# Attention scores as 64-row matmul pairs in one batch, with queries and keys of two heads on 128 rows

## The diff under test

Queries and keys of a pair are stored as they come from the projection, two heads on 128 rows, in a high and a low tile. Each score tile of 128 queries and one head is then three products over 64 rows (high x high, high x low, low x high) in place of two over 128 rows; the two heads alternate, one on the rows 0 to 63 and one on 64 to 127. All eighteen products of a step stand in one batch after block 3 of the queries, over the banks 0 to 5 (4 and 5 being those of the value products). Each projection is evacuated by one instruction per engine instead of two, and the doubling of the queries is gone. The softmax takes the tiles in the order 0, 2, 4, 1, 3, 5, and the sum of value halves moves ahead of it. In the last pair the output projections are put in another order around the scores. Blank lines are left out below.

```diff
@@ -44,7 +44,7 @@
 TILES = WO_TILE + KT
 LAST_TILES = TILES - RING
-SCORE_PLACES = (3, 4, 5)
+SCORE_PLACE = 3
 TRANSPOSES_FROM, VALUES_FROM = 2, 5
 LEAD = 2
@@ -79,10 +79,9 @@
-        q_high, k_parts = h_hi[:, V0:V0 + 4, :], h_lo[:, V0:V0 + 4, :]
-
-        q_more = sb("q_more", [P, 2, N], F32R)
-        q_low = (h_hi[:, V0 + 7, :], h_lo[:, V0 + 7, :]), (q_more[:, 0, :], q_more[:, 1, :])
+
+        q_hi, k_hi = h_hi[:, V0:V0 + 2, :], h_hi[:, V0 + 2:V0 + 4, :]
+        q_lo, k_lo = h_lo[:, V0:V0 + 2, :], h_lo[:, V0 + 2:V0 + 4, :]
         pt_hi, pt_lo = h_hi[:, V0 + 4:V0 + 7, :], h_lo[:, V0 + 4:V0 + 7, :]
         w_raw = sb("w_raw", [P, RING, F], F32)
         w_hi, w_lo = sb("w_hi", [P, RING, F], F32R), sb("w_lo", [P, RING, F], F32R)
@@ -144,12 +143,14 @@
         acc = bank[6:8]
         layer_acc = bank[4:8]
-        score_bank = [bank[i] for i in (0, 1, 2, 3, 0, 1)]
+        score_bank = bank[0:6]
+
+        ROW_TILES = (0, 2, 4, 1, 3, 5)
         def pt_bank(a, g):
             if isinstance(a, int) and a == PAIRS - 1:
                 return bank[(2, 3)[g % 2]]
-            return bank[(0, 2, 3)[g % 3]]
+            return bank[(0, 2, 1)[g % 3]]
         out_bank = [bank[i] for i in (4, 5)]
@@ -176,11 +177,10 @@
         biv_loaded, bo_loaded = sem("biv_loaded"), sem("bo_loaded")
         x_hi_done, x_lo_done = sem("x_hi_done"), sem("x_lo_done")
         w_hi_done, w_lo_dve, w_lo_pool = sem("w_hi_done"), sem("w_lo_dve"), sem("w_lo_pool")
-        q_doubled = sem("q_doubled")
         first_half_loaded = [sem(f"first_half_loaded{t}") for t in range(FIRST_TILES)]
         first_half_hi, first_half_lo = sem("first_half_hi"), sem("first_half_lo")
         tile_done = sem("tile_done")
-        acc_hi, half_hi = sem("acc_hi"), sem("half_hi")
+        acc_hi, pair_hi = sem("acc_hi"), sem("pair_hi")
         acc_free = sem("acc_free")
         consts = sem("consts")
         consts_dve = sem("consts_dve")
@@ -454,16 +454,8 @@
             def evacuate(t, u, slot, which):
                 act.wait_ge(tile_done, t + 1)
-                for h in range(2):
-                    here = slice(h * D, (h + 1) * D)
-                    nc.scalar.activation((q_high, k_parts)[which][here, 2 * slot + h, :], acc[which][here, 0:N],
-                                         ACT.Identity, bias=bcol[here, ds(u, 1)]).then_inc(half_hi, 1)
-
-            def double(par, h):
-
-                here, there = slice(h * D, (h + 1) * D), slice((1 - h) * D, (2 - h) * D)
-                nc.scalar.activation(q_high[there, 2 * par + h, :], q_high[here, 2 * par + h, :].bitcast(F32),
-                                     ACT.Copy).then_inc(q_doubled, 1)
+                nc.scalar.activation((q_hi, k_hi)[which][:, slot, :], acc[which][:, 0:N],
+                                     ACT.Identity, bias=bcol[:, ds(u, 1)]).then_inc(pair_hi, 1)
             def att_half_out(a, h):
@@ -482,10 +474,11 @@
             def v_high(a, par):
                 nc.scalar.activation(v_slots(par, EVEN_HIGH, ODD_HIGH), v_pair(a), ACT.Copy).then_inc(vp_hi_done, 1)
-            def exps(a, tiles=range(2 * NT)):
-                for i in tiles:
-
-                    act.wait_ge(masked, 2 * NT * a + (i + 1))
+            def exps(a, places=range(2 * NT)):
+                for place in places:
+                    i = ROW_TILES[place]
+
+                    act.wait_ge(masked, 2 * NT * a + (place + 1))
                     nc.scalar.activation(probs[:, i, :], probs[:, i, :], ACT.Exp, bias=neg_max[:, i:i + 1],
                                          scale=-1.0, accum_out=row_sum[:, i:i + 1]).then_inc(exp_done, 1)
@@ -511,20 +504,16 @@
                     if isinstance(j, int) and a == 0:
                         act.wait_ge(v2_ready, 2 * NT)
-                    v_high(a, 1 - par)
                     if not (isinstance(j, int) and j < 2):
                         att_half_out(a - 1, 1)
+                    v_high(a, 1 - par)
                     exps(a, range(0, 5))
                     split(t + LEAD + 1, s0 + 1, raws)
                     exps(a, range(5, 6))
                     pt_high(a, (0, 1))
                 evacuate(t, L1_TILES + 2 * j, par, 0)
-
-                act.wait_ge(half_hi, 4 * j + 2)
-                for h in range(2):
-                    if attend:
-                        pt_high(a, (2 + h,))
-                    double(par, h)
+                if attend:
+                    pt_high(a, (2, 3))
                 if not (isinstance(j, int) and j < 2):
                     att_high(a - 1)
                 if attend:
@@ -544,10 +533,10 @@
             a = PAIRS - 1
+            att_half_out(a - 1, 1)
             split(WO_TILE + 2, 2, (WO_TILE + 2) // RING + 1)
             split(WO_TILE + 3, 3, (WO_TILE + 3) // RING + 1)
             v_high(a, 1)
-            att_half_out(a - 1, 1)
             exps(a)
             act.wait_ge(tile_done, WO_TILE)
@@ -741,21 +730,13 @@
                     nc.vector.tensor_tensor(v2[:, n, h * HALF:(h + 1) * HALF], bank[2 * n + h][:, :],
                                             row[:, h * HALF:(h + 1) * HALF], ALU.add).then_inc(v2_ready, 1)
-            for slot in range(2):
-                for h in range(2):
-                    nc.vector.memset(q_low[slot][h][(1 - h) * D:(2 - h) * D, :].bitcast(F32), 0.0)
-
             def evacuate_pair(u, slot, which):
-                for h in range(2):
-                    dve.wait_ge(half_hi, 2 * (u - L1_TILES) + (h + 1))
-                    here, there = slice(h * D, (h + 1) * D), slice((1 - h) * D, (2 - h) * D)
-                    low = k_parts[there, 2 * slot + h, :] if which else q_low[slot][h][here, :]
-                    ins = nc.vector.scalar_tensor_tensor(
-                        out=low, in0=acc[which][here, 0:N], scalar=bcol[here, ds(u, 1)],
-                        in1=(q_high, k_parts)[which][here, 2 * slot + h, :].bitcast(F32),
-                        op0=ALU.add, op1=ALU.subtract)
-                ins.then_inc(acc_free, 1)
+                dve.wait_ge(pair_hi, (u - L1_TILES) + 1)
+                nc.vector.scalar_tensor_tensor(
+                    out=(q_lo, k_lo)[which][:, slot, :], in0=acc[which][:, 0:N], scalar=bcol[:, ds(u, 1)],
+                    in1=(q_hi, k_hi)[which][:, slot, :].bitcast(F32),
+                    op0=ALU.add, op1=ALU.subtract).then_inc(acc_free, 1)
             def add_halves(a, h):
@@ -767,8 +748,8 @@
                 nc.vector.tensor_tensor(att_sum[here, :], out_bank[h][here, 0:N], att_half[here, :], ALU.add)\
                     .then_inc(sum_done, 1)
-            def mask_scores(a, i):
-
+            def mask_scores(a, place):
+                i = ROW_TILES[place]
                 dve.wait_ge(scores_ready, 2 * NT * a + (i + 1))
                 dve.sem_inc(scores_seen, 1)
@@ -777,9 +758,10 @@
                                                scale=-SCALE, scalar=3.0e38, op0=ALU.add, op1=ALU.min,
                                                accum_out=neg_max[:, i:i + 1]).then_inc(masked, 1)
-            def normalise(a, tiles):
-
-                dve.wait_ge(exp_done, 2 * NT * a + (tiles[-1] + 1))
+            def normalise(a, places):
+
+                dve.wait_ge(exp_done, 2 * NT * a + (places[-1] + 1))
+                tiles = [ROW_TILES[place] for place in places]
                 cols = slice(tiles[0], tiles[-1] + 1, 2)
                 then_settle(nc.vector.reciprocal(row_inv[:, cols], row_sum[:, cols]))
                 for i in tiles:
@@ -804,20 +786,18 @@
                     dve.wait_ge(res_ready, NT)
                 else:
                     dve.wait_ge(pt_ready, 2 * NT * a)
-                last = u is None
-                for i in range(6 if last else 5):
-                    mask_scores(a, i)
-
-                normalise(a, (0, 2))
-                normalise(a, (4,))
-                if not last:
-                    mask_scores(a, 5)
-                normalise(a, (1, 3))
+                if not (isinstance(a, int) and a == 0):
+                    add_halves(a - 1, 1)
+                for place in range(4):
+                    mask_scores(a, place)
+                normalise(a, (0, 1))
+                mask_scores(a, 4)
+                normalise(a, (2,))
+                mask_scores(a, 5)
+                normalise(a, (3, 4))
                 pt_low(a, (0,))
                 normalise(a, (5,))
                 pt_low(a, (1,))
-                if not (isinstance(a, int) and a == 0):
-                    add_halves(a - 1, 1)
                 pt_low(a, (2,))
                 if u is not None:
                     evacuate_pair(u, par, 0)
@@ -953,23 +933,19 @@
                             last[1].then_inc(v2_acc, 1)
                 last[1].then_inc(tile_done, 1)
-            def scores(a, par, b):
-                q = slice(b * P, (b + 1) * P)
-                if b == 0:
-
-                    pe.wait_ge(q_doubled, 2 * a + 2)
-                if b == 2:
-
-                    pe.wait_ge(masked, 2 * NT * a + 2)
-
```

(43 more changed lines are left out.)

## The program it belongs to

```python
N = 384; H = 16; D = 64                     # x is (384, 1024), all weights (1024, 1024)
q = x @ wq.T + bq
k = x @ wk.T + bk
v = x @ wv.T + bv
q2 = (q @ wiq.T + biq).reshape(N, H, D).transpose(1, 0, 2)
k2 = (k @ wik.T + bik).reshape(N, H, D).transpose(1, 0, 2)
v2 = (v @ wiv.T + biv).reshape(N, H, D).transpose(1, 0, 2)
mask = _build_mask(edge_index, edge_type, edge_type_weights, x.dtype)
scores = jnp.einsum('hnd,hmd->hnm', q2, k2) / np.sqrt(D) + mask[None]
attn = jax.nn.softmax(scores, axis=-1)
out = jnp.einsum('hnm,hmd->hnd', attn, v2).transpose(1, 0, 2).reshape(N, 1024)
return _layernorm(x + (out @ wo.T + bo), axis=-1)
```

## The kernel as it stood

| | before |
|---|---|
| median of 3 runs | 297.7 us (297.44 to 297.91) |
| profiled execution, its own time | 297.57 us |
| its span | 295.8 us |
| TensorE matmuls busy | 289.2 us, 98% of the span, 1640 instructions |
| VectorE busy | 200.8 us, 68% |
| ScalarE busy | 175.9 us, 59% |
| GpSimd busy | 141.3 us, 48% |
| mean granted TensorE clock | 0.995 |
| chain that ended last | TensorE 96%, VectorE 1%, ScalarE 1% |

### One profiled run, no edit

The page is one execution under the profiler, slowest core; times in us unless marked ns, Lnnn a source line. Parts: engine busy times, 40 slices in busy tenths (PEclk is TensorE's granted clock), DMA queues, the critical chain, the costliest instruction groups (busy, mean ns, idle before and its releaser), DMA issues.

```text
span 295.8 us, 5260 instructions
## 1 busy us (share of the span) xinstructions
PE 289.2 (98%) x1640; PEld 274.3 (93%) x1640; DVE 200.8 (68%) x494; ACT 175.9 (59%) x331; POOL 141.3 (48%) x124
## 2 busy tenths in 40 slices
PE   8999999999999999999999999999999999999992
PEld 8999999999999998888999999999999998888882
DVE  4879977667766774204468798888888888833184
ACT  4863234433443352421298999999999999934432
POOL 2000635545555552659955354636372727845600
PEclk9999999999999999999999999999999999999998
DMA  7979556443662438826211303121222222410013
GB/s 220 377 237 334 190 190 191 139 156 131 213 214 91 131 135 334 306 73 196 97 38 63 115 16 129 48 94 54 88 70 71 71 71 71 161 55 0 2 71 142
DMA packets 14318, 39.83 MB, mean 135 GB/s; under 512 B 3200, under 2 KB 4832, under 8 KB 14176
## 3 DMA queue, kind: packets, MB, share of 16 engines
q1 hardware_dynamic: 12192, 38.38, 37.6%
q0 software_dynamic: 1680, 0.62, 1.1%
q10 hardware_dynamic: 432, 0.66, 0.8%
HBM read 37.44 MB, written 2.21 MB: 134 GB/s over the span
## 4 chain that ended last, share of the span: by engine, by line
PE 96%; DVE 1%; ACT 1%; issue 0%
PE bank L900 21%; PE bank L891 19%; PE bank L893 19%; PE bank L892 19%; PE bank L998 6%; PE bank L981 5%; PE bank L967 3%; PE bank L971 3%; PE bank L909 2%; DVE h_lo L793 0%; ACT h_hi L499 0%; ACT res L576 0%; ACT h_hi L394 0%; DVE att_sum L767 0%; DVE stats L865 0%
## 5 line engine op out<-in xcount | busy, mean ns | idle before, releaser
L337 POOL DMA_INDIRECT mask_cells<-cell_value,cell x48 | 53.6, 1117 | 75.1 <-DMA mask_cells<-cell_value,cell 31.3
L308 POOL TENSOR_TENSOR w_lo<-w_raw,w_hi 128x1024 fp32r<-128x1024 f32 x20 | 47.6, 2405 | 42.9 <-DVE probs L786 38.8
L891 PE MATMUL bank<-x_hi,w_hi 128*128 128x384 f32 x192 | 64.3, 335 | 0.0
L893 PE MATMUL bank<-x_hi,w_lo 128*128 128x384 f32 x192 | 64.1, 334 | 0.0
L892 PE MATMUL bank<-x_lo,w_hi 128*128 128x384 f32 x192 | 64.1, 334 | 0.0
L394 ACT ACTIVATE w_hi<-w_raw 128x1024 fp32r<-128x1024 f32 x50 | 52.4, 1054 | 19.3 <-PE bank L900 13.6
L440 ACT ACTIVATE h_hi<-bank,bcol 128x384 f32 (+1 forms) x24 | 14.0, 581 | 57.0 <-PE bank L893 57.0
L891 PE MATMUL bank<-h_hi,w_hi 128*128 128x384 f32 x128 | 46.4, 362 | 0.0
L603 DVE TENSOR_TENSOR w_lo<-w_raw,w_hi 128x1024 fp32r<-128x1024 f32 x30 | 36.6, 1223 | 12.5 <-ACT w_hi L394 10.2
L893 PE MATMUL bank<-h_hi,w_lo 128*128 128x384 f32 x128 | 43.0, 336 | 0.0
L892 PE MATMUL bank<-h_lo,w_hi 128*128 128x384 f32 x128 | 42.9, 335 | 0.0
(11 more groups left out here) (104 smaller groups left out, 530.6 us busy)
## 6 DMA issues: line engine op xcount, KB each, us to landing
w_raw<-weights SPq DMA_DIRECT2D x54, 512.0 KB
probs<-key_rows SPq DMA_DIRECT2D x6, 512.0 KB
res<-x_rows SPq DMA_DIRECT2D x1, 1536.0 KB, 6.7
out<-res SPq DMA_DIRECT2D x6, 256.0 KB, 2.0
v<-x_t SPq DMA_DIRECT2D x6, 192.0 KB, 5.7
w_raw<-weights SPq DMA_DIRECT2D x3, 256.0 KB, 4.2
mask_cells<-cell_value,cell POOLq DMA_INDIRECT x48
mask_cells<-mask SPq DMA_DIRECT2D x1, 576.0 KB, 4.4
```

What stands on the lines that cost most here:

```text
L308: nc.gpsimd.tensor_tensor(lo, w_raw[:, s, cols], hi.bitcast(F32), ALU.subtract)\
L337: nc.gpsimd.indirect_dma_start(out=mask_cells, out_offset=bass.IndirectOffsetOnAxis(ap=cell[:, c:c + 1], axis=0), in_=cell_value[:, c:c + ...
L891: pe.matmul(out_ps, w_hi[:, s, cols], moving_hi, start=(k == 0), stop=False)
L893: return pe.matmul(out_ps, w_lo[:, s, cols], moving_hi, start=False, stop=(k == KT - 1))
```

## Measured

The edit hardly moved the run time (-0.28%).

The changed kernel takes 296.64 us against 297.78 us, medians of 20 runs each: a ratio of 0.9972, interval 0.9962 to 0.9981. It is faster by 1.1 us, where 3.4 us were forecast. The span went from 295.8 to 294.7 us. The 20 runs of the changed kernel fall in two groups, fourteen of 296.36 to 296.80 us and six of 297.57 to 298.04 us, and the profiled execution (296.42 us) is one of the first; the kernel before lies between 297.44 and 298.04 us.

What follows compares the result with a forecast made beforehand. TensorE was taken to bound each pair step, so its slots count: 297.7 us less 4.2 us for slots saved plus 0.8 us allowed for waits gives 294.3 us, range 292.9 to 298.0 us.

Steps and rivals of the forecast that it cites:

- three TensorE slots saved: Score products of each pair step: twelve slots, 2.07 us, become nine, 1.56 us; 0.52 us saved in each of eight steps, 4.2 us.
- the bound: In one whole pair step, 208.50 to 223.00 us, TensorE is busy all 14.50 us, so its slot count sets the time.
- ScalarE's relief: In each step ScalarE, at 13.48 us, loses two copies of 0.52 us and two half evacuations, no longer a close second.
- 64-row products of two heads run together: In the score batch, eighteen products on separate array halves and banks take nine slots; rival, one after another, 306.0 us; slower 0.20.
- two weight loads fit in one slot: In the score batch, two loads look possible in 0.173 us, since transposes with their loads take 0.08 us each.
- nine slots at full pace: The eighteen score products of a step cost nine slots of 0.173 us, 1.56 us, if the halves run together.
- the break-even: In the score batch, a pair of halves at 0.231 us would cancel the saving; chance of slower 0.20.
- The allowance for waits: Transposes and value products come nearer to the softmax in each step: 0.1 us a step, 0.8 us in all, added.
- The slack at the first value product: Before the change, a transposed block's low part came about 0.5 us ahead of need, about what the change takes away.

## Review

### Why the prediction named the right side and missed the size

The forecast was 294.3 us, from 297.7 us less 4.2 us for three TensorE slots saved in each of eight steps, plus 0.8 us for waits. A slot is the distance between the starts of two 384-column products in a dense stream, 0.173 us. Measured were 296.64 us, 1.1 us faster instead of 3.4.

**The main cause.** Going from full 128-row products to 64-row products and back costs TensorE 0.41 us a batch, and the batch saved only 3 x 0.173 = 0.52 us. Net 0.11 us are left per step by the sum; 0.085 us were measured (14.46 against 14.54 us, six steps each). The starts around a batch show it: 0.26 and 0.29 us going in, 0.27 and 0.28 us coming out, where a slot is 0.173 us, and the first weight load of the other shape starts with its product and not ahead of it. Why it does isn't shown. The runs isolate the price. With the nine pairs replaced by nine full products in the same place, the four distances were a slot each. With the pairs parted into two batches, four more came in each step, and the kernel took 302.1 us. That parted kernel with full products had none around the scores and took 297.4 us, at the same places, banks and waits. With nine products on one half of the array alone, the four distances were 0.27 and 0.28 us again, in and out, so it isn't the second weight load.

**Right: the bound.** TensorE's slots set the time of a step; ScalarE's relief does not. ScalarE lost 2.3 us of 13.48 in a step, and a kernel with that relief and as many full products as before kept the old step, 14.53 us.

**Right: 64-row products of two heads run together.** Eighteen pass in nine slots of 0.173 us; two weight loads fit in one slot. The Trainium skill, TensorE: Matmul & The Clock Gate, in The mechanism (part 3), says that matmuls on different row groups run concurrently; the two starts of a pair, within 0.01 us of each other, and the 0.17 us from pair to pair agree. The order in the program didn't matter either: with three products of one head ahead of three of the other, they still started in twos, in a step of 14.46 us. The same section of the Trainium skill holds that matmuls are strictly in program order in start and end; the starts recorded here differ from that, and the measurement decides.

**The step that failed: nine slots at full pace.** The sum took the batch as 9 x 0.173 = 1.56 us and asked only whether two loads fit in one slot. Nothing was put down for entering and leaving the other shape. With it the batch costs 1.97 us, 0.219 us for each pair, just under the 0.231 us that the prediction itself named as the break-even. 4.2 us of saving become 8 x 0.11 = 0.9 us. One of the eight gave nothing at all: in the last pair TensorE waited inside the batch, ahead of the last third of the scores, for the banks of the value halves (two distances of 0.34 and 0.28 us in place of 0.173), and that step took 17.54 us against 17.53. The same section of the Trainium skill says that a weight load overlaps with matmuls in flight only where the row groups differ. For a load of another shape the trace agrees: at both changes 0.25 us pass without a load. For loads of the same shape it differs: full loads start 0.17 us ahead of their product, under a product on the same rows.

**The allowance for waits, 0.1 us a step, met next to nothing in the changed kernel's steady steps, and would have been too small without the switch.** The slack at the first value product was larger than the 0.5 us reckoned: before, its operand, the low part of a transposed block, was done at 215.94 us and the product started at 216.78, 0.84 us later. After, it is 215.77 and 216.19 us, 0.42 us, so no wait. But with full products in the nine slots, so without the switch, the step was 14.40 us and the kernel 295.9 us, not the 293.3 us that taking 3.3 us away gives: TensorE then waited 0.30 to 0.37 us a step for the banks of the value halves, whose two sums VectorE makes only after GpSimd has read the old one. That is the wait which the last pair shows in the changed kernel too; in the steady steps the switch covered it, so that the small allowance held there was luck. With the last third of these full products placed later, that wait went, but the softmax came too late, and TensorE waited 0.20 us ahead of the transposes and 0.30 us at the first value product (step 14.59 us). So three limits lie close together, and the forecast would have been too low even with a free switch.

**What was put down to nothing and was worth something.** Of the 1.13 us between the two traces, 0.51 us come from six steady steps. Most of the other 0.6 us lies at the ends: 0.23 us in the first step, of which some 0.1 us is what its own batch saves, and 0.34 us behind the last transposes. There, the kernel before waits once for a low part: TensorE's starts at 266.60 and 267.32 us stand 0.26 us further apart than the two products between them take, and VectorE began to make the operand only at 266.71 us, after an idle 1.92 us. In the changed kernel that wait is gone. A kernel with the old number of full products and all the rest of the change took 297.05 us, 0.998 of the kernel before (0.9968 to 0.9996), so this part is measured as a gain, but its size only roughly. Which of the edits (fewer evacuations, new order, no doubling) removes that wait wasn't parted.

**A delay that can take the whole gain back.** Six of the 20 runs of the changed kernel took 297.57 to 298.04 us, as long as the kernel before. None of the six has a trace. But three variants of the changed kernel were profiled in an execution of 297.06 to 298.16 us, and all three show one thing that no other trace here does: GpSimd's scatter of the mask ended late, so that the transfer which loads it was issued at 136.7 to 137.1 us, against 132.5 to 132.8 us. GpSimd makes low parts of weights behind it, and TensorE then reached the first transposes 0.95 to 1.36 us later. That the six runs are of this kind is likely, not shown, and why the scatter is late stays open.

### What to carry to other kernels

Packing two short contractions into one slot works, but each stay in the other shape of the array, from entering to leaving it, had the same price here, 0.41 us, for nine, six or three pairs: count the slots saved per stay against it, and make as few stays as possible. With 0.173 us saved by three pairs in place of four full products, a stay needs more than seven such pairs to pay. Before counting slots taken off a busy engine as time, read how much earlier each of its later inputs will be ready; here the value products had 0.84 us to spare, while two banks of the scores, with nine slots at full pace, came free 0.3 us too late.

### What the runs showed of the hardware

- TensorE between products over 128 rows and over 64 rows: the first two starts after each change stand 0.26 to 0.29 us apart in place of 0.173 us (384 columns, clock granted 1.00), with the same size for pairs and for products on one half alone. The second of the two, 0.28 us, also follows a wait for a bank without a change of shape.
- 64-row products on different halves of the array overlap even when three of one half stand before three of the other in the program: the two of a pair started 0.01 us apart, and the pairs 0.17 us apart.
- A busy share of TensorE hides all of this: it is 14.46 of 14.46 us in the step after and 14.50 of 14.50 us before.
